# Moving the second group normalisation into an earlier pass and re-staging gate and self-attention over seven rounds

**Trace summary.** One profiled execution on the slowest core, in us unless ns is written; L12 is line 12 of the kernel. 1 busy time (PEld: TensorE's weight loads), 2 busy tenths in 40 slices (PEclk: granted clock), 3 DMA queues, 4 the chain that ended last, 5 costly groups with the idle time before them and its releaser, 6 DMA issues. The chain is left out here.

```text
span 2305.0 us, 40585 instructions
## 1 busy us (share of the span) xinstructions
PE 1888.4 (82%) x15572; PEld 1215.3 (53%) x15572; DVE 1408.7 (61%) x2847; ACT 898.2 (39%) x2181; POOL 274.6 (12%) x77
## 2 busy tenths in 40 slices
PE   2799999999999999778778999994377776876768
PEld 1355555566666665566656677762134443444446
DVE  4676677765555554322222455554899989999984
ACT  0444444444444445333333444441123333233332
POOL 1000000000000000000000000001243434434340
PEclk9899999999999999899888999997578888887879
DMA  2122322375657656888878665642112112121101
GB/s 96 46 81 71 105 71 77 113 197 171 188 166 215 187 163 165 191 222 217 214 220 218 164 153 160 156 113 74 42 42 70 46 54 70 57 68 56 59 28 43
DMA packets 264469, 279.45 MB, mean 121 GB/s; under 512 B 208788, under 2 KB 234772, under 8 KB 264280
## 3 DMA queue, kind: packets, MB, share of 16 engines
q1 hardware_dynamic: 264120, 276.59, 42.8%
q0 software_dynamic: 160, 0.26, 0.0%
HBM read 161.21 MB, written 115.61 MB: 120 GB/s over the span
## 5 line engine op out<-in xcount | busy, mean ns | idle before, releaser
L484 DVE TENSOR_TENSOR vk<-p_vk,mask_vo 128x512 f32<-128x512 f32 x256 | 176.8, 691 | 556.7 <-PE p_vk L378 556.7
L1449 POOL TENSOR_TENSOR rstd<-var,minus_half 128x32 f32<-128x32 f32 x32 | 173.9, 5433 | 1896.3 <-DVE var L1025 1896.3
L414 PE MATMUL p_dw<-tw,qd 98*64 98x98 f32 x3072 | 244.0, 295 | 90.7 <-ACT agg_out L627 63.2
L414 PEld LDWEIGHTS p_dw<-tw,qd 98*64 98x64 f32 x3072 | 200.4, 206 | 154.7 <-ACT agg_out L627 80.7
L627 ACT ACTIVATE agg_out<-p_dw 128x294 f32<-128x294 f32 x256 | 106.4, 416 | 332.2 <-PE p_dw L414 254.0
L600 ACT ACTIVATE half_b<-p_qkv 98x384 f32<-98x384 f32 x256 | 125.2, 489 | 233.6 <-PE p_qkv L337 231.7
L437 PE MATMUL p_g<-o,w_proj 128*128 128x392 f32 x512 | 206.5, 529 | 3.0 <-DVE var L540 2.4
L337 PE MATMUL p_qkv<-w_qkv,half_a 128*98 128x384 f32 x512 | 190.8, 496 | 6.7 <-DVE half_a L556 6.7
L337 PE MATMUL p_qkv<-w_qkv,z_odd 128*98 128x384 f32 x512 | 190.4, 495 | 1.8 <-DVE z_odd L556 1.8
L390 PE MATMUL p_out<-vk,qr 128*49 128x136 f32 x2048 | 173.6, 291 | 1.0 <-DVE oN L499 1.0
L635 ACT ACTIVATE o<-p_turn 128x196 f32<-128x196 f32 x256 | 85.2, 333 | 163.0 <-PE p_turn L399 162.1
(11 more groups left out here) (176 smaller groups left out, 3191.4 us busy)
## 6 DMA issues: line engine op xcount, KB each, us to landing
qkv_scratch<-half_b SPq DMA_DIRECT2D x32, 1176.0 KB
qd<-qkv_scratch SPq DMA_DIRECT2D x64, 588.0 KB
agg_scratch<-agg_out SPq DMA_DIRECT2D x128, 294.0 KB, 5.5
tw<-in_w_toep SPq DMA_DIRECT2D x128, 220.5 KB
x_scratch<-xb SPq DMA_DIRECT2D x32, 784.0 KB, 5.2
half_a<-agg_scratch SPq DMA_DIRECT2D x48, 392.0 KB, 6.9
half_b<-agg_scratch SPq DMA_DIRECT2D x48, 392.0 KB, 6.7
half_a<-in_x SPq DMA_DIRECT2D x16, 784.0 KB, 4.8
```

Of the source, the lines that this page charges most:

```text
L414: mm = pe.matmul(p_dw[NP * cp:NP * cp + NP, PR * s:PR * s + PR], qd[:, QB % 2, :, ch - QB_CH * qb], tw[:, SB % 2, :, 6 * (F % SB_FILLS) + ...
L484: v.tensor_tensor(dst[:, :, 0:128].rearrange("p k (c n) -> p k c n", c=HC), src[:, :, 0:2 * D].unsqueeze(2).to_broadcast([128, 4, HC, 2 * D]),
L1449: done(g.tensor_tensor(rstd[k][:, :, :].rearrange("p t b -> p (t b)"), var[k][:, :], W["minus_half"][:, :], ALU.pow), f"rstd{k + 2}")
```

**Old kernel.**

| | before |
|---|---|
| median of 3 executions | 2308.43 us (2307.52 to 2308.8) |
| the profiled execution's own time | 2306.92 us |
| its span | 2305.0 us |
| TensorE matmul busy | 1888.4 us (82%) |
| VectorE busy | 1408.7 us (61%) |
| ScalarE busy | 898.2 us (39%) |
| GpSimd busy | 274.6 us (12%) |

**Computes.**

```python
x = x + L0(gn(x))   # 1x1 convolution with gathered class weights
x = x + L1(gn(x))   # multi-scale linear attention: qkv, 5x5 depthwise, grouped 1x1, projection, scale and shift
x = x + L2(gn(x))   # spatial gate:
#   v = gn(x) as (b*32, 8, 49); idx = argmax of v.sum(1); q_val = v at idx
#   sim = (q_val . v) * D(idx) * zero + (v.mean(2) . v) * one     # D: mean of two Gaussians in row and column
#   ctx = (sim - mean) / (std + 1e-5) * weight + bias;  result = gn(x) * sigmoid(ctx)
x = x + L3(gn(x))   # self-attention in each image over 49 positions:
#   f, g, hh = Wq x, Wk x, Wv x; beta = softmax(f^T g, axis 0); result = gamma * hh beta + gn(x)
```

**Patch.** The second normalisation (mean, centring, squares, variance, scaling) leaves the rounds and is done in the second pass of `layer_one_phase`, as new slot tasks `gate_...`; what goes to DRAM is then the normalised z2, with the means, the group averages (`gate_gap`) and a deviation (`gate_std`) kept on chip. The rounds read z2 once, where they read x2 twice, and x3 is formed as gated z2 plus the mean, with z2's deviation added into the gate. The gate's rows become 32 groups x 4 quarters = 128 partitions of 196 columns. Rounds now hold chunks of seven ages, with five z2 buffers, three z3, two x4 and two prod. The reciprocal root of the third normalisation stays on GpSimd; its scaling becomes two VectorE operations, one for each channel half, in different places of the round. The sums of the exponentials come from ScalarE's accumulation. Core of the diff:

```diff
-        V_AT = {(0, "a"): [("proj", 3, -2)], (0, "b"): [("var", 0, 1)], (1, "a"): [("scale", 0, 1)],
+        V_AT = {(0, "a"): [("proj", 3, -2)], (0, "b"): [("var", 0, 1)], (0, "c"): [("gate_sum", 0, -2)],
+                (2, "c"): [("gate_centre", 0, -2)], (6, "a"): [("gate_var", 0, -2)], (1, "a"): [("scale", 0, 1)],
...
-                (3, "c"): [("l0", 3, 1), ("sum", 1, 1)], (4, "c"): [("centre", 1, 1)],
+                (3, "c"): [("l0", 3, 1), ("sum", 1, 1)], (4, "c"): [("gate_square_sum", 0, -2), ("centre", 1, 1)],
...
-                (7, "a"): [("scale", 1, 1)], (7, "b"): [("proj", 2, -1)], (7, "c"): [("square_sum", 0, 2)]}
+                (7, "a"): [("scale", 1, 1)], (7, "b"): [("proj", 2, -1)], (7, "c"): [("gate_scale", 0, -2), ("square_sum", 0, 2)]}
...
+        def v_gate(v, what, n):
+            c2 = n - chunks
+            gate = gate_z[c2 % 2]
+            if what == "gate_sum":
+                v.wait_ge(pg_read, turn["proj", n, 3] + 1)
+                v.tensor_reduce(stat[:, 0, :], by_image(xb[:, n % 2, :, :]), AX.X, ALU.add).then_inc(gate_summed, 1)
...
+                v.tensor_tensor(by_image(gate), by_image(xb[:, n % 2, :, :]), over_positions(W["gate_mean"][:, c2, :, :]),
+                                ALU.subtract).then_inc(gate_centred, 1)
...
+                v.tensor_tensor(by_image(gate), by_image(gate), over_positions(rstd[:, :, :]),
+                                ALU.mult).then_inc(gate_scaled, 1)
...
-            run(v_sum, norm3, 1)
-            run(v_hot, gate)
-            run(v_x4, leave, 1)
-            run(v_mean, norm3, 1)
-            run(v_mean, norm2, 0)
-            run(v_centre, norm3, 1)
-            run(v_picked, gate)
-            run(v_centre, norm2, 0)
-            run(v_square_sum, norm3, 1)
-            run(v_dist, gate)
-            run(v_var, norm3, 1)
-            run(v_max, attend)
-            run(v_dsum, gate)
-            run(v_sim, gate)
-            run(v_spread_of_sim, gate)
-            run(v_square_sum, norm2, 0)
-            run(v_context, gate)
-            run(v_var, norm2, 0)
-            run(v_probs, attend)
-            run(v_sum, intake, 0)
-            run(v_x3, gate)
-            run(v_scale, norm2, 0)
-            run(v_gap, norm2)
-            run(v_scale, norm3, 1)
-            run(v_x4, attend, 0)
+            run(v_dsum, 3)
+            run(v_scale, 5, 0)
+            run(v_sim, 3)
+            run(v_x4, 6, 1)
+            run(v_ssq, 3)
+            run(v_centre, 4)
+            run(v_picked, 2, 0)
+            run(v_context, 3)
+            run(v_square_sum, 4)
+            run(v_find, 1)
+            run(v_max, 5)
+            run(v_var, 4)
+            run(v_gate, 3)
+            run(v_picked, 2, 1)
+            run(v_dist, 1)
+            run(v_qv, 2)
+            run(v_probs, 5)
+            run(v_gated, 3, 0)
+            run(v_prod, 2)
+            run(v_scale, 4, 1)
+            run(v_gated, 3, 1)
+            run(v_hot, 1)
+            run(v_x3, 3)
+            run(v_sum, 3)
+            run(v_x4, 5, 0)
...
-                for i in range(2):
-                    mm = pe.matmul(p_group[G * i:G * i + G, 0, 0:HALF], sel[:, t, :], by_half(src[:, t, :])[:, i],
+                for q in range(4):
+                    mm = pe.matmul(bank[G * q:G * q + G, 0:QC], sel[:, t, :], src[:, t, QC * q:QC * q + QC],
...
+            run(pe_gap, 2)
+            run(pe_turn, 6)
+            run(pe_gate, 4, 1)
+            run(pe_sim, 3)
+            run(pe_out, 6, 0)
+            run(pe_out, 6, 1)
+            run(pe_hot, 2, 0)
+            run(pe_fg, 5)
+            run(pe_mean, 4)
+            run(pe_hh, 5, 0)
+            run(pe_sums, 1)
+            run(pe_scores, 5)
+            run(pe_hh, 5, 1)
+            run(pe_hot, 2, 1)
+            run(pe_var, 4)
+            run(pe_hh, 5, 2)
+            run(pe_hh, 5, 3)
+            run(pe_gate, 3, 0)
```

More of the change, by code:

```diff
@@ L319, in due @@
                 n = g // UN + ahead
-                if 0 <= n < (NP2 if what == "proj" else chunks):
+                if what == "proj":
+                    here = 0 <= n < NP2
+                elif what.startswith("gate"):
+                    here = chunks <= n < NP2
+                else:
+                    here = 0 <= n < chunks
+                if here:
                     yield what, n, k
@@ L576, in v_slot @@
         def v_slot(v, g, slot):
             for what, n, k in due(V_AT, g, slot):
-                v_group(v, what, n, k)
+                if what.startswith("gate"):
+                    v_gate(v, what, n)
+                else:
+                    v_group(v, what, n, k)
         def v_step(v, g):
@@ L652, in a_root, with a_gate_square, a_gate_root @@
             a.activation(std[:, :], var[:, :], ACT.Sqrt).then_inc(std_ok, 1)
+        def a_gate_square(a, c2):
+            a.wait_ge(gate_centred, c2 + 1)
+            wait(a, gate_summed, 2 * c2)
+            a.activation(sq[:, :, :], gate_z[c2 % 2], ACT.Square).then_inc(gate_squared, 1)
+        def a_gate_root(a, n):
+            a.wait_ge(pg_read, turn["gate_stat", n, 1] + 1)
+            wait(a, gate_guess, n - chunks)
+            a.activation(std[:, :], var[:, :], ACT.Sqrt).then_inc(gate_std, 1)
         def a_residual(a, P):
@@ L693, in a_step @@
                 a_square(a, c + 2, 0)
+            if u == 3 and chunks <= c - 2 < NP2:
+                a_gate_square(a, c - 2 - chunks)
+            if u == 6 and chunks <= c - 2 < NP2:
+                a_gate_root(a, c - 2)
             if u in (0, 6) and 0 <= c + 1 < chunks:
@@ L770, in sp_step @@
                 sp_store_raw(sp, (g - 4) // UN, (g - 4) // 4 % 2)
-            if u == 1 and 0 <= c - 2 < NP2:
+            if u == 1 and 0 <= c - 2 < chunks:
                 sp_store_part(sp, c - 2)
-            if u == 2 and chunks <= c < NP2:
+            if u == 3 and chunks <= c < NP2:
                 sp_load_part(sp, c)
+            if u == 0 and chunks <= c - 3 < NP2:
+                sp_store_gate(sp, c - 3 - chunks)
             if u == 3 and 0 <= c and c + 2 < chunks:
@@ L809, in _ @@
             for b in range(2):
-                sp.wait_ge(xb_st[b], 16 * chunks)
+                sp.wait_ge(xb_st[b], 16 * (chunks // 2))
+                sp.wait_ge(z2_st[b], 16 * (chunks // 2))
         @block.tensor
@@ L899, in gate_and_attention_phase @@
[L899 to L924, removed]
+        z2 = [sb(f"z2_{i}", [128, KT, COLS]) for i in range(Z2S)]
@@ new lines, in gate_and_attention_phase @@
+        x3 = [sb(f"x3_{i}", [128, KT, COLS]) for i in range(X3S)]
+        z3 = [sb(f"z3_{i}", [128, KT, COLS]) for i in range(Z3S)]
+        x4 = [sb("x4_0", [128, KT, COLS]), sb("x4_1", [128, KT, COLS])]
+        prod = [sb("prod0", [128, KT, COLS]), sb("prod1", [128, KT, COLS])]
+        pick = sb("pick", [128, KT, COLS])
+        gx = sb("gx", [128, KT, COLS])
+        gapped = sb("gapped", [128, KT, COLS])
+        zc = sb("zc", [128, KT, COLS])
+        sq = sb("sq3", [128, KT, COLS])
+        stat = sb("stat3", [128, 2, KT * NB])
@@ new lines, in gate_and_attention_phase @@
+        ruler = sb("ruler", [128, 2, NQ, HW])
+        row_ends = sb("row_ends", [128, HW - 1])
+        s_sb = sb("s_sb", [128, QC])
+        hot = sb("hot", [128, QC])
+        best = sb("best", [128, NQ])
+        last = sb("last", [128, NQ])
+        below = sb("below", [128, NQ, HW - 1])
+        at_row = sb("at_row", [128, 2, NQ])
+        apart = sb("apart", [128, 2, NQ * HW])
+        dist2 = sb("dist2", [128, 2, NQ * HW])
+        gauss = sb("gauss", [128, 2, NQ * HW])
+        dsum = sb("dsum", [128, QC])
@@ new lines, in gate_and_attention_phase @@
+        gap_sim = sb("gap_sim", [128, QC])
+        sim = sb("sim", [128, QC])
+        simsq = sb("simsq", [128, QC])
+        tanh = sb("tanh", [128, QC])
+        gate = sb("gate", [128, QC])
+        ssum = sb("ssum", [128, NQ])
+        ssq = sb("ssq", [128, NQ])
+        sstd = sb("sstd", [128, NQ])
+        sstd_eps = sb("sstd_eps", [128, NQ])
+        sinv = sb("sinv", [128, NQ])
+        half_par = sb("half_par", [128, 2])
+        half_zero = sb("half_zero", [128, 1])
+        inv_scale = sb("inv_scale", [128, 1])
@@ L926, in gate_and_attention_phase @@
+        rate = sb("rate", [128, 2])
+        log_norm = sb("log_norm", [128, 1])
+        one_std = sb("one_std", [128, chunks, NQ])
         f_sb = sb("f_sb", [G + 2, COLS])
@@ L934, in gate_and_attention_phase @@
         beta = sb("beta", [PR, 2, 4, PR])
-        p_wide = ps("p_wide", [128, 2, 512])
-        p_group = ps("p_group", [128, 2, 512])
+        p_sum = ps("p_sum", [128, 512])
+        p_stat = ps("p_stat", [128, 512])
+        p_rows = ps("p_rows", [128, 2, 512])
         p_a = ps("p_a", [128, 2, 512])
         p_b = ps("p_b", [128, 2, 512])
[L941 to L948, removed]
+        names = """consts params logged std_mm met_sp met_g
+            s_mm s_ev gapped gap_mm gap_ev best at_best counted last hot below row col apart dist2 gauss dsum
```

(118 more changed lines are left out.)

526 lines of the change are left out of this document (240 added, 286 removed).

**Predicted.** The prediction took VectorE to set the time of gate and attention; 2308 - 180 (rounds) + 10 (fill and drain) + 16 (delays) + 12 (last chunk) = 2166 us, lowered to 2155 for short rounds, range 2095 to 2215.

**Effect.** Faster: a run takes 8.2% less time than it did.

The changed kernel takes 2115.78 us (median of 4 executions, 2115.13 to 2125.83) where the kernel before takes 2307.97 us in the same comparison: a ratio of 0.9184, 95% interval 0.9151 to 0.9217. The forecast was 2155 us, 2095 to 2215. The profiled execution took 2115.13 us, with a span of 2113.3 us.

The account below looks back on a forecast made before the run.

Parts of the forecast that it names:

- VectorE sets the time of the old rounds; it works 37.1 us and waits 3.8: Gate and attention part before: VectorE sets the time, working about 37.1 us of a 40.97 us round and waiting about 3.8.
- The new round, from its work: Gate and attention after: VectorE and TensorE nearly level at about 25.5 and 27 us, so a full round of 29 to 30.
- 180 for the rounds: Gate and attention: shorter full rounds save about 180 us over 16 chunks.
- 10 given back: Gate and attention: fill and drain of the deeper pipeline give back some 10 us.
- 11 for the short rounds: Gate and attention: short rounds shrink too, which lowers the forecast sum from 2166 to 2155 us.
- its 28: Second pass of layer one: the charges of 16 us for delays and 12 us for the last chunk, together.
- VectorE's 25.5 us: New gate and attention round: VectorE's work after the passes leave and gate operations are halved in length, about 25.5 us.
- The second pass takes most of the moved work for nothing: Second pass of layer one: most of the 139 us of moved VectorE work fits into VectorE's waits.
- 16 us for delays: Second pass: products that TensorE waits for come later, 1 us a chunk, 16 us in all.
- 12 for the last chunk: End of second pass: last chunk's bare chain of sum, centring, squares, scaling and store before the barrier, 12 us.
- TensorE would speed up as its idle time shrinks: Gate and attention: TensorE, at about 30 us a round partly at half clock, falls to about 27 as group sums quicken.

**Why the time fell, and where the prediction was right and wrong.**

**Main cause.** Before, a round of gate and attention was a closed ring. VectorE worked 21.6 us from the group means to the gate; 0.9 us went for the tanh and hand-over; then TensorE worked 18.5 us without a wait through the gate product, the attention outputs and the next sums, up to the next means: 40.97 us. The changed kernel takes these tasks from chunks of different age, so that no round has to wait for its own gate and outputs, and VectorE's own work sets the round: 26.7 us of 27.20. In a full round VectorE works 10.8 us less and waits 3.0 us less (3.5 to 0.5). From the first chunk's centring to the last one's the rounds took 608.7 us before and 398.4 after, 210 of the 226.6 us by which the rounds' part shrank; layer one gave some 35 us back.

Both halves of the change are needed, and the runs show it. Taking the four whole-chunk passes out of the rounds in the old order, all but for a few columns, brought 33 us (2276.6 us; the round 40.2, VectorE idle for 8.8 us of it). Putting four such passes back into the changed kernel cost 104 us (2220.1 us; the round 34.1, VectorE busy for 98.5%). With as many whole-chunk passes in the rounds as before, the rest of the change is thus worth some 89 us, or 113 without the 24 us that the passes cost in the second pass. Those 113 hold the new lists, the added buffers, the gate on 128 partitions and the exponentials' sums on ScalarE together. The last two make VectorE's work shorter even with the four passes back (33.6 us a round against 37.45), so less than 113 us are the order's own. Which part opened the ring was not separated, nor was the third scaling in two operations tried as one.

That the old round is the sum of its two halves and the hand-over shows in the full rounds of six kernels with the old order: as it was, with the passes narrowed, with a product moved out of TensorE's half, and with TensorE's waits filled by matmuls that nobody reads. VectorE's half stayed at 21.5 to 22.5 us (19.9 to 20.4 with the passes narrowed), while TensorE's half went from 14.0 to 20.2 us and the round with it, from 37.1 to 42.7 us.

**"VectorE sets the time of the old rounds; it works 37.1 us and waits 3.8": wrong.** This is the step that failed. A share of 91% looked like the limit. But VectorE's waits were the ring closing, and they grew to take back what was removed: 6 us less work gave 0.8 us in a round in steady state, and 1.25 in the mean of twelve.

**The new round, from its work: 2.3 us too long, and partly by luck so near.** The forecast took the new VectorE work (25.5 us) and TensorE's (27), called them level and said 29 to 30. Measured: VectorE 26.7, TensorE 24.7, round 27.2. Two errors go against each other here: the work was 1.2 us short, and the 4 us for waits were 3.5 too many. The old round less the removed work would have given 29.4 us as well, and the same subtraction fails in the old order (34.6 against 40.2 measured). So the number does not bear out the premise. TensorE came out lower at a granted clock of 1.00 in these rounds against 0.83 before; with four passes put back and the clock at 0.95 the same list took 26.5 us. The 2.3 us are worth 37 us over 16 rounds. The rounds' part fell by 226.6 us where the forecast's terms give 181 (180 for the rounds, 10 given back, 11 for the short rounds), 46 more, and layer one took 7 more than its 28: that is the 39 us between 2155 and 2115.8.

**VectorE's 25.5 us: 1.2 short.** One 4-column operation takes 1.90 us in full rounds where it was priced with the short ones, at 0.16, because it is held until GpSimd's product ends. These 1.74 us are more than the whole gap. With that product started later the same hold-up fell on another operation (0.36 to 2.96 us) and the kernel took 2129.5 us.

**The second pass takes most of the moved work for nothing: right, and 7 us too cheap.** The forecast had 16 us for delays and 12 for the last chunk. Layer one ended 35 us later, give or take the 18 us by which its end differs among six executions of the old one. Of this, 12.3 us is the last chunk's chain behind its last projection (1604.5 to 1616.8 us), about as forecast; the delays are the term that was too small. With the passes narrowed there the kernel took 2091.8 us, so their bodies, with the squares and the later place of the store, cost 24.0 us, for 114 us of VectorE work.

**TensorE would speed up as its idle time shrinks: right, and more than a detail.** In the old order its slow clock was part of the ring. With a 3.7 us product moved out of the TensorE half, in the variant with narrowed passes, that half was 16.75 us in a round with the granted clock at 0.82, and 20.0 us in a round at 0.75, because the matmuls behind the gate then ran at the lower level for longer (0.93 to 1.67 us for two of them); the kernel took 2272.5 us, 4 less. With the waits filled by spare matmuls the half was 14.0 us and the round 37.1. Still the clock is the smaller cause: filled in this way, the kernel before gained 1.7 us a round, 20 us over twelve rounds, and 10 us in all, as the spare matmuls lengthen its last rounds. TensorE's half fell there from 18.5 to 16.15 us, through which VectorE worked without a wait.

**What to carry to other kernels.**

Before you price a removed operation by an engine's busy share, walk once round the steady round through its waits. If two engines' stretches add up to the round, neither is the limit alone: work taken from one inside its own stretch counts, and work taken beside the other's stretch becomes a wait. For a re-staged loop, add up each engine's work in the new round and ask which waits stay, and don't subtract from the old round. Compare several rounds before you trust one, as rounds of one execution can differ by 3 us. Look at which GpSimd operation runs beside each short VectorE operation.

**What the runs showed of the hardware.**

**A VectorE and a GpSimd instruction can hold each other up, and who comes second waits for the whole of the other.** A `tensor_scalar` of 4 columns took 1.90 us and ended 0.02 us after the GpSimd product that ran; a `tensor_tensor` with both inputs in SBUF took 2.96 us instead of 0.36. In the run with four more passes the centring, which starts after the product there, took 3.70 us where it takes 1.79, and the short operation was at 0.16. The Trainium skill, "SBUF — State Buffer", section "Who interferes with whom", states that a VectorE instruction in a 2-port mode or with two SBUF inputs and a GpSimd instruction that reads SBUF exclude each other, and that the one that issued first keeps the ports for its whole length. The traces agree: in the changed kernel the centring starts at 1889.69, ahead of the product, and keeps its 1.79 us, while the product takes 3.55 us instead of 2.82. By the same section of the Trainium skill `tensor_reduce` does not contend on this chip. The trace agrees: in the run with four more passes a reduction (1879.58 us, 1.78 long) is still running when the product starts (1880.71), and both keep their usual 1.78 and 2.82 us.

**TensorE's clock follows its waits and prices the work behind them.** The gate's first matmuls took 1.68 us after a wait of 3.0 us and 0.93 us with the wait filled. A round's granted clock lay at 0.83 before, at 0.71 to 0.86 from round to round in the old order with the passes narrowed and the product moved, and at 0.91 to 0.95 with the waits of that kernel filled. Rounds of one execution, with the same TensorE work, differed by over 3 us.
